# Reordering the weight preparation of a Mamba-2 block with a ternary feed-forward layer

## The edit

Three things are moved and three are cut differently. The three feed-forward loads that come first are issued in the setup, ahead of those of W_out, into three slots; the x part of W_in is staged in the space of the quantized W_up and W_gate, and the scratch output of the absolute values goes to `res`. The product of W_out and norm_w (`fold`) comes after `fresh`. The sums of W_up are taken within the first convolution steps, and the sums of a matrix stand beside the quantization of the one before, with an empty filler entry after each. Each scale stage is split in two: part 0 reduces on VectorE and starts the all-reduce, part 1 reads its answer. The z part of W_in is prepared later in the convolution steps. conv_w, conv_b and norm_w are handed over with the partition first, so that each partition reads one contiguous row.

```diff
-        x_stage = hid[:, :, :, :].rearrange("p a e t -> p (a e t)").bitcast(F32).rearrange("p (k n) -> p k n", k=KD)
+        x_stage = Wug[:, :, :, :].rearrange("p m k e -> p (m k e)").bitcast(F32).rearrange("p (k n) -> p k n", k=KD)
         x1T32 = x1T[:, :, :, :].rearrange("p a k t -> p (a k t)").bitcast(F32).rearrange("p (x d) -> p x d", d=D)
         stageO = [x1[:, :, :], x1T32]
-        junk = Wdown[:, :, :].rearrange("p e d -> p (e d)").bitcast(F32)[:, 0:DI]
+        junk = res[:, :, :].rearrange("p s d -> p (s d)")
         stageF = hid[:, :, :, :].rearrange("p a e t -> p (a e t)").bitcast(F32).rearrange("p (s n) -> p s n", s=2)
-        FW = stageF.shape[2]
+        stageF = [stageF[:, 0, :], stageF[:, 1, :], Wdown[:, :, :].rearrange("p e d -> p (e d)").bitcast(F32)]
+        FW = stageF[0].shape[1]
...
             out.append([("win_lo", 10)])
-            out += [[("zabs", 0), ("zabs", 1)], [("zabs", 2), ("zabs", 3)], [("zscale",), ("win", 11)]]
+            out += [[("zabs", 0), ("zabs", 1)], [("zabs", 2), ("zabs", 3), ("zscale", 0)], [("zscale", 1), ("win", 11)]]
             for k in range(12, 15):
                 out.append([("win", k), ("win_lo", k - 1)])
             out.append([("win_lo", 14)])
             return out
 
         def out_pieces():
-            out = [[("oabs", 0), ("oabs", 1)], [("oabs", 2), ("oabs", 3)], [("oscale",), ("wout", 0)]]
+            out = [[("oabs", 0), ("oabs", 1)], [("oabs", 2), ("oabs", 3), ("oscale", 0)], [("oscale", 1), ("wout", 0)]]
             for k in range(1, 4):
                 out.append([("wout", k), ("wout_lo", k - 1)])
             out.append([("wout_lo", 3)])
             return out
 
         def ffn_weight_pieces():
-            out = []
+            out = [[("fabs", 0, k)] for k in range(PIECES)] + [[("fscale", 0, 0)], [("fscale", 0, 1)]]
             for m in range(3):
-                out += [[("fabs", m, k)] for k in range(PIECES)]
-                out.append([("fscale", m)])
-                out += [[("fquant", m, k)] for k in range(PIECES)]
+                for k in range(PIECES):
+                    out.append([("fquant", m, k)] + ([("fabs", m + 1, k)] if m < 2 else []))
+                if m < 2:
+                    out[-1].append(("fscale", m + 1, 0))
+                    out.append([("fscale", m + 1, 1)])
             return out
...
             plan = [("setup",)] + sum(win[:3], [])
             mix = [mixer_step(0, n) for n in range(MIXER_STEPS)]
             mix[0].insert(0, ("fresh", 0))
-            plan += merged(mix[:XT + 1], win[3:XT + 8])
-            plan += merged(mix[XT + 1:], win[XT + 8:])
+            mix[2].append(("fold",))
+            for n in range(PIECES):
+                mix[2 + 2 * n] += wf.pop(0)
+            plan += merged(mix[:XT + 1], win[3:XT + 4])
+            plan += merged(mix[XT + 1:], win[XT + 4:])
             plan += [("mask", 0, 0), ("mask", 0, 1), ("xs", 0)]
-            plan += merged(wo, wf[:6])
-            filler = wf[6:]
+            plan += merged(wo, wf[:PIECES])
+            filler = sum([[item, []] for item in wf[PIECES:]], [])
...
-        def ffn_load(m, again, k):
-
-            n = 2 * PIECES * m + PIECES * again + k
-            return n % 2, n // 2 + 1
+        ffn_loads = [stage for stage in plan if stage[0] in ("fabs", "fquant")]
+
+        def ffn_load(stage):
+
+            n = ffn_loads.index(stage)
+            mine = [m for m in range(n + 1) if ffn_slot(m) == ffn_slot(n)]
+            return ffn_slot(n), len(mine), ffn_loads[mine[-2]] if len(mine) > 1 else None
+
+        def ffn_slot(n):
+
+            kept = len(ffn_loads) - PIECES
+            return n % 3 if n < kept else (n - kept) % 2
...
                     for k in range(KD):
                         dma.dma_start(x_stage[:, k, :], W_in_v[:, k, DI:2 * DI]).then_inc(d_x[k], 16)
                     small = [
-                        (cw[:, :, :], conv_w.rearrange("(c p) w -> p c w", p=P)),
-                        (cb[:, :], conv_b.rearrange("(c p) -> p c", p=P)),
+                        (cw[:, :, :], conv_w),
+                        (cb[:, :], conv_b.rearrange("p c o -> p (c o)")),
                         (dtb[:, :], dt_bias.partition_broadcast(P)),
                         (negA[:, :], A_log.partition_broadcast(P)),
                         (dskip[:, :], Dp.partition_broadcast(P)),
-                        (nw[:, :], norm_w.rearrange("(c p) -> p c", p=P)),
+                        (nw[:, :], norm_w.rearrange("p c o -> p (c o)")),
                     ]
                     with nc.allow_non_contiguous_dma("small parameters"):
                         for dst, src in small:
                             dma.dma_start(dst, src).then_inc(d_small, 16)
+                    dma.dma_start(z_stage, W_in_v[:, :, 0:DI]).then_inc(d_z, 16)
+                    for n in range(3):
+                        load_ffn(n)
                     for k in range(2):
                         dma.dma_start(stageO[k], W_out_v[k]).then_inc(d_wo[k], 16)
-                    dma.dma_start(z_stage, W_in_v[:, :, 0:DI]).then_inc(d_z, 16)
                     load_u(1)
-                    load_ffn(0)
-                    load_ffn(1)
                 elif kind in ("fabs", "fquant"):
-                    n = 2 * PIECES * i[0] + PIECES * (kind == "fquant") + i[1] + 2
-                    if n < len(loads):
+                    n = ffn_loads.index(stage) + 3
...
+                    sp.wait_ge(a_abso, 4)
...
-            def scale_of(total, reduced, done, top, inv, col, ready):
-
-                ve.tensor_reduce(tmp[col], total, AX.X, ALU.max).then_inc(done, 1)
+            def scale_of(total, reduced, done, top, inv, col, ready, part):
+
+                if part == 0:
+                    ve.tensor_reduce(tmp[col], total, AX.X, ALU.max).then_inc(done, 1)
+                    return
...
-                    m = i[0]
+                    m, part = i
                     mean, upper, lower = (wsc[:, k + m:k + m + 1] for k in (32, 4, 7))
-                    dv.wait_ge(a_fabs, PIECES * (m + 1))
-                    ve.tensor_reduce(sum3[:, m:m + 1], sums[:, m * PIECES:(m + 1) * PIECES], AX.X,
-                                     ALU.add).then_inc(v_fsc, 1)
+                    if part == 0:
+                        dv.wait_ge(a_fabs, PIECES * (m + 1))
+                        ve.tensor_reduce(sum3[:, m:m + 1], sums[:, m * PIECES:(m + 1) * PIECES], AX.X,
+                                         ALU.add).then_inc(v_fsc, 1)
+                        continue
...
+                    dv.wait_ge(v_win, WIN_X)
...
                     all_max(tmp[1], tmp[0], g_xmax)
+                elif kind == "fold":
                     gp.wait_ge(d_small, 96)
                     for x in range(XT):
                         row = stageO[x // XH][:, x % XH, :]
                         gp.wait_ge(d_wo[x // XH], 16)
                         ge.tensor_tensor(row, row, nw[:, x:x + 1].broadcast_to([P, D]), ALU.mult).then_inc(g_wsc, 1)
-                elif kind == "zscale":
+                elif kind == "zscale" and i[0] == 0:
                     gp.wait_ge(v_zsc, 1)
                     all_max(tmp[5], tmp[4], g_zmax)
-                elif kind == "oscale":
+                elif kind == "oscale" and i[0] == 0:
                     gp.wait_ge(v_osc, 1)
                     all_max(tmp[3], tmp[2], g_omax)
-                elif kind == "fscale":
+                elif kind == "fscale" and i[1] == 0:
...
+    def by_partition(a):
+        return a.reshape(a.shape[0] // P, P, -1).transpose(1, 0, 2)
...
-        "conv_w": g["L0_attn_conv_w"],
-        "conv_b": g["L0_attn_conv_b"],
+        "conv_w": by_partition(g["L0_attn_conv_w"]),
+        "conv_b": by_partition(g["L0_attn_conv_b"]),
```

More of the change, by code:

```diff
@@ L57, in build @@
     H = Dp.shape[0]
-    CD = conv_w.shape[0]
+    CD = conv_w.shape[0] * conv_w.shape[1]
     NS = (CD - DI) // 2
@@ L62, in build @@
     DP = W_inT.shape[1]
-    TAPS = conv_w.shape[1]
+    TAPS = conv_w.shape[2]
     HALO = TAPS - 1
@@ L105, in build @@
         Wout = sb("Wout", [P, 2, XT, D], F16)
-        Wup = sb("Wup", [P, KD, DE], F8)
-        Wgate = sb("Wgate", [P, KD, DE], F8)
+        Wug = sb("Wug", [P, 2, KD, DE], F8)
+        Wup, Wgate = Wug[:, 0, :, :], Wug[:, 1, :, :]
         Wdown = sb("Wdown", [P, ET, D], F8)
@@ L210, in build @@
         d_wo = [sem(f"d_wo{i}") for i in range(2)]
-        d_ffn = [sem(f"d_ffn{i}") for i in range(2)]
+        d_ffn = [sem(f"d_ffn{i}") for i in range(3)]
         d_res = [sem(f"d_res{i}") for i in range(2)]
@@ L476, in sync_program @@
             out_v = out.rearrange("b (h c p) d -> p (b h) c d", p=P, c=NC)
-            loads = [(m, again, k) for m in range(3) for again in range(2) for k in range(PIECES)]
             def load_ffn(n):
[L480 to L486, removed]
+                kind, m, k = ffn_loads[n]
+                slot, nth, before = ffn_load(ffn_loads[n])
+                if before:
```

(36 more changed lines are left out.)

## What the kernel has to compute

```python
zxbcdt = u @ W_in.T                       # z, xBC, dt
xBC = silu(causal_conv4(xBC, conv_w) + conv_b)
dt = softplus(dt + dt_bias); A = -exp(A_log)
# chunks of 64 tokens: decays, y_diag, states, scan, y_off
y = y_diag + y_off + Dp * x
yg = y * silu(z)
yg = yg * rsqrt(mean(yg * yg) + eps) * norm_w
x = layernorm(u + yg @ W_out.T)

def ternary_quant(w):
    scale = mean(abs(w)) + 1e-8
    return clip(round(w / scale), -1, 1) * scale
up, gate = x @ ternary_quant(W_up).T, x @ ternary_quant(W_gate).T
out = layernorm(x + (silu(up) * gate) @ ternary_quant(W_down).T)
```

## The kernel as it stood

| what | value |
|---|---|
| profiled execution | 1950.44 us |
| its span | 1949.2 us |
| TensorE busy | 1657.7 us (85%) |
| VectorE busy | 1263.3 us (65%) |
| ScalarE busy | 700.8 us (36%) |
| GpSimd busy | 650.5 us (33%) |
| TensorE busy from 100 to 150 us | 15.31 of 50.00 us |
| TensorE busy from 300 to 350 us | 48.83 of 50.00 us |
| TensorE busy from 640 to 860 us | 201.85 of 220.00 us |
| bytes read from memory | 48.85 MB |

### Its profile

One profiled execution on the slowest core, in us unless ns is written; L12 is line 12 of the kernel. 1 busy time (PEld: TensorE's weight loads), 2 busy tenths in 40 slices (PEclk: granted clock), 3 DMA queues, 4 the chain that ended last, 5 costly groups with the idle time before them and its releaser, 6 DMA issues. The chain is left out here.

```text
span 1949.2 us, 22169 instructions
## 1 busy us (share of the span) xinstructions
PE 1657.7 (85%) x8272; PEld 853.5 (44%) x8272; DVE 1263.3 (65%) x2021; ACT 700.8 (36%) x1119; POOL 650.5 (33%) x585
## 2 busy tenths in 40 slices
PE   3636679979999789979899788997899799999888
PEld 1323334445444344435444444444444354445443
DVE  4764777557767578557776577665775567766544
ACT  4724334323433335323443134323343224433222
POOL 2134610246104550236302561045502462036500
PEclk8768789989999899989999899998999899999999
DMA  5133330000100010000100000000100000000000
GB/s 185 63 123 133 136 118 1 0 17 17 33 1 6 17 38 6 1 6 23 38 1 1 17 18 32 1 6 17 38 7 1 11 17 17 1 1 17 17 1 22
DMA packets 26828, 58.67 MB, mean 30 GB/s; under 512 B 5728, under 2 KB 6240, under 8 KB 24672
## 3 DMA queue, kind: packets, MB, share of 16 engines
q1 hardware_dynamic: 26720, 57.24, 8.6%
HBM read 48.85 MB, written 8.39 MB: 29 GB/s over the span
## 5 line engine op out<-in xcount | busy, mean ns | idle before, releaser
L1279 POOL TENSOR_TENSOR work<-a,tri_le 128x1024 f16<-128x1024 f16 x128 | 256.2, 2024 | 503.1 <-PE ps L584 503.1
L676 PE MATMUL ps<-x1T,Wup 128*128 128x512 f16 x1024 | 244.4, 382 | 16.2 <-DVE work L1180 14.8
L557 PE MATMUL ps<-uTs,Win 128*128 128x512 f16 x960 | 226.0, 389 | 37.3 <-DVE Win L994 30.8
L676 PE MATMUL ps<-x1T,Wgate 128*128 128x512 f16 x1024 | 243.1, 380 | 0.0
L685 PE MATMUL ps<-Wdown,hid 128*128 128x512 fp8e4 x1024 | 229.7, 379 | 1.3 <-DVE hid L1190 0.8
L557 PE MATMUL ps<-Win,uTs 128*128 128x512 f16 (+1 forms) x1152 | 203.6, 326 | 5.4 <-DVE work L1144 4.9
L1190 DVE TENSOR_TENSOR hid<-work,hid 128x512 f16<-128x512 f32 x128 | 110.2, 861 | 134.3 <-ACT hid L854 134.3
L1101 DVE SCALAR_TENSOR_TENSOR work<-work,ps 128x512 f32<-128x512 f32 x64 | 43.9, 687 | 234.1 <-ACT work L798 234.1
L1068 DVE SCALAR_TENSOR_TENSOR work<-work,cw 128x512 f32<-128x512 f32 x240 | 179.8, 749 | 5.7
L658 PE MATMUL ps<-Wout,work 128*128 128x512 f16 x768 | 172.6, 382 | 5.6 <-DVE work L1156 5.6
L845 ACT ACTIVATE work<-ps,wsc 128x512 f32<-128x512 f32 x128 | 87.2, 686 | 212.0 <-PE ps L676 212.0
(11 more groups left out here) (154 smaller groups left out, 2403.2 us busy)
## 6 DMA issues: line engine op xcount, KB each, us to landing
uTf<-in_uT SPq DMA_DIRECT2D x8, 1024.0 KB, 5.5
hid<-in_W_upT SPq DMA_DIRECT2D x8, 1024.0 KB, 4.8
res<-in_u SPq DMA_DIRECT2D x32, 256.0 KB, 2.7
hid<-in_W_gateT SPq DMA_DIRECT2D x8, 1024.0 KB, 4.7
hid<-in_W_downT SPq DMA_DIRECT2D x8, 1024.0 KB, 5.5
out_y<-x SPq DMA_DIRECT2D x32, 256.0 KB, 2.0
hid<-in_W_inT SPq DMA_DIRECT2D x4, 512.0 KB, 8.4
work<-in_W_inT SPq DMA_DIRECT2D x1, 2048.0 KB, 13.0
```

The lines of the kernel that those rows point to most:

```text
L557: ins = te.matmul(dst, w if channels_out else x, x if channels_out else w, start=(k == 0 and wi == ui), stop=(k == KD - 1 and wi == 1))
L676: ins = te.matmul(b[:, :], Wm[:, k, e * P:(e + 1) * P], x1T[:, part, k, :], start=(k == 0 and part == 0), stop=(k == KD - 1 and part == 1))
L1279: ge.tensor_tensor(am[:, 2 * g + part, :].rearrange("p (h i) -> p h i", h=HG), a16[:, part, c * H + g * HG:c * H + (g + 1) * HG].unsqueeze ...
```

## On the chip

Run time went up by 0.51%.

The changed kernel takes 1962.43 us (median of 6 runs, 1959.85 to 1966.48) against 1953.46 us for the kernel before (6 runs, 1950.48 to 1954.42). The ratio is 1.0051, with a 95% interval of 1.0037 to 1.0064: 9 us slower, where 11 us faster had been forecast.

A forecast was written before the change was run, and what follows sets the result against it. TensorE is nearly always busy from about 300 us; before that, VectorE's waits for GpSimd can be won. About 3 us before phase two plus 8 us in it make 11 us: 1942 us, between 1931 and 1951 us.

The forecast's parts named there:

- The early clearing: First phase: clearing ahead of the W_out product starts the convolution 8.0 us earlier; VectorE loses some 4 us beside that product.
- The rest of the first phase: Convolution steps: ScalarE's four sums of W_up and the late z part cost 1 us; phase two begins about 3 us earlier.
- I count 8 us won of the 13.7: Phase two: of VectorE's waits of 6.05 and 7.68 us for the totals of W_gate and W_down, 8 us are won.
- The way to the other side: All-reduces in chunks one and three delay state products, ScalarE's sums the convolution: 11 us and 7 more lost, 1960 us.
- chance of 0.08 for slower: Whole kernel: slower 0.08, against 0.80 for faster by over 0.2% and 0.12 for within 0.2%.
- The contiguous parameters and the third slot: Parameter and weight loads: worth nothing by themselves, since VectorE is not waiting for those loads.

## Afterwards

### Why the prediction was wrong

The main cause of the slower kernel is the new order of the list that phase two of the first tile follows. Phase two is the part in which the tile's four chunks go through the mixer while VectorE quantizes the feed-forward matrices beside them. With this list alone put back, and everything else of the change kept, the kernel took 1953.92 us against 1952.67 us for the kernel before, a ratio of 1.0004 (0.9995 to 1.0013) where the changed kernel had 1.0051. About half of the list's loss of 9 us lies in where it puts two of GpSimd's all-reduces, those that take the totals of W_gate and W_down across the partitions. With the totals left out (each partition quantizes by its own mean) the changed kernel got 19.1 us faster and the kernel before 14.6 us: the change made them 4.5 us dearer, with an interval of about the same size either way, and the timelines give 4.7 us.

- **The early clearing paid, but by another path.** GpSimd clears the state before the first convolution can run. The prediction put the clearing ahead of the product of W_out and norm_w and took 8 us of earlier convolution, less 4 us that VectorE loses beside that product. GpSimd's idle time after an all-reduce was to stay ahead of the clearing. It did not: the clearing followed the all-reduce at once and was done 18 us earlier, and the convolution then waited 5.58 us for ScalarE. It started 9.7 us earlier, at 27.70 instead of 37.44 us, so that the 8 us came out near is partly luck. Leaving the product out gave about 4 us. With the clearing moved alone the kernel took 1948.27 us against 1951.57 us, 3 of the 4 us.

- **The rest of the first phase was mis-sized.** What else changes ahead of phase two was put at 1 us of loss, so that phase two would begin 3 us earlier. It began 4.5 us later, at 124.71 us. The lead shrank to 5.2 us beside the product, and to 1.1 us by the last SiLU of the convolution; 2.3 us of that came back when the sums of W_up, which ScalarE takes within the convolution steps, were moved out. The lead turned round at GpSimd's first mask (the product from which the decays within a chunk are made). The all-reduce for the z part of W_in had moved to 85 us, and GpSimd then stood idle for 7.48 us ahead of that mask. With the z part put back the mask started at 87.57 instead of 92.84 us and phase two at 119.50 us; the timed runs show only 1 to 2 us of this, within their interval. A second quantization placed ahead of phase two accounts for part of the rest: with one, as before, it began at 122.68 us. As a whole ScalarE's early sums were a gain: without them the ratio was 1.0080.

- **The step that failed: "I count 8 us won of the 13.7".** The prediction held that with each total split in two stages VectorE has other work during its waits of 6.05 and 7.68 us, and that GpSimd's idle time around the all-reduces, which then delays the next chunk, takes back less than 6 us of these 13.7. The two waits did go. But GpSimd still stood idle, 5.94 and 9.56 us around the total of W_gate and 7.56 and 7.21 us around that of W_down. In the new list these stretches stood ahead of the product for the state of chunk one and ahead of a mask of chunk three, both of which the chunk waits for, and VectorE waited 9.31 and 9.32 us there. Instead of getting 8 us shorter, phase two up to the second tile's dt grew from 181.7 to 187.6 us. With no totals at all it was 166.9 us in the old list and 168.2 us in the new one: the totals cost 14.8 us of the old list and 19.4 us of the new. The old list had such a product behind an all-reduce as well, in chunk two (7.20 us idle), but there VectorE had two quantization steps to do meanwhile and waited only 1.85 us for the state.

- **The way to the other side was named, and came nearer.** The prediction gave 1960 us for the case that the all-reduces inside chunks one and three hold up the chunk by their full idle time and ScalarE's sums hold up the convolution; 1962.4 us was measured. Its first half happened. Its second did not count, since ScalarE's sums were a gain as a whole; that 1960 us came so close is partly luck. A chance of 0.08 for slower was too low: the 8 us had no row behind them, while the 7.20 us of idle time after an all-reduce had one.

What stays open: how much of the first phase's loss reaches the end, and what makes the list's loss outside the all-reduces' places. The contiguous parameters and the third slot, which the prediction put at nothing, were not tried alone. The first tile's marks and the timed ratios differ by up to 3 us, and the tiles behind the first, with the same work, took 1647.3 us in the one profile and 1651.8 us in the other.

### What to carry to other kernels

A wait that moves from one engine's list to another is not removed: before a stage is split to hide it, look at what stands behind it in the list of the engine that does the work. Here the two halves of a total were hidden on VectorE and the idle time around it fell on GpSimd's next product, which the whole chunk was waiting for. If an operation is expensive wherever it stands, replace it rather than move it: with every reduction across partitions taken from GpSimd (a product with ones on TensorE for a total, and for a largest value a product of ones with a diagonal matrix) the kernel before went from 1949.56 to 1858.32 us, ten times what the order of the list was worth. But look at the new engine's list as well. With the three totals alone on TensorE the kernel before took 1948.73 us against 1949.56 us, no gain: TensorE reached the product before VectorE had the sum, and everything behind it in its list waited too, once for 24.7 us.

### What the runs showed of the hardware

GpSimd stood idle on both sides of an all-reduce of 128 values once phase two had begun, 5.7 to 8.5 us ahead of it and 6.7 to 9.6 us behind it when ordinary arithmetic followed, though most all-reduces themselves last 0.4 us. Two in a row (109.88 and 110.20 us in the changed kernel) paid it once. A clearing right behind one did not pay it (18.02, then 18.24 us); with the clearing moved alone, the product behind the clearing did, 8.15 us. Where GpSimd had long been waiting for VectorE's value, the all-reduce followed it at once (84.68 us, then 84.98 us), so the time ahead had already passed. The trace lists MODIFY_POOL_CONFIG instructions at the lines of the all-reduces, 24 for 14 all-reduces in the changed kernel, each some 0.01 us long; what fills the idle time it does not say. The Trainium skill, GPSIMD Engine Reference, section Engine selection, gives GpSimd as the engine for a reduction along the partitions. For 128 single values the measurement decides otherwise: 0.88 and 0.28 us on VectorE with a small product on TensorE, against some 14 us of GpSimd.

VectorE's operations on SBUF tiles get slower beside GpSimd's: three convolution steps take 2.32 us alone and 3.64 or 3.84 us beside the product, and the product 10.4 instead of 8.1 us. Copies of three values went from 0.17 to 1.00 and 0.96 us there. An operation with one of its two inputs in PSUM was not slowed: in the kernel before, the same step took 0.69 us beside a mask (at 156.43 us) and 0.67 us with GpSimd idle (at 165.06 us). By the Trainium skill, GPSIMD Engine Reference, section Key points, the two engines share their SBUF interfaces, with contention for VectorE instructions in a 2-port mode or with two SBUF inputs; the convolution steps have two, and the trace agrees.
